# A fused attention and mixture-of-experts block on one core: stores of the routed rows merged, ScalarE and TensorE orders changed

## The chip, the cores and the metric

One Trainium2 chip, one of its cores. The metric is the device time of one execution in microseconds. The kernel before took 139.57 us (median of 3 runs, 137.28 to 140.03).

## The reference

Input x is 32 sequences of 64 tokens with 128 features; ctx has the same shape.

```python
x = x + attention(layernorm(x), ctx, ctx)   # 16 heads of 8; xPos rotation, decay mask, no softmax;
                                            # a norm per head, times silu(layernorm(x) @ g_w.T + g_b),
                                            # then @ out_w.T + out_b
x = x + ffn(layernorm(x))

def ffn(x):                                 # 8 experts, hidden size 512, one expert for each token
    scores = softmax(x @ Wg + bg)
    top = argmax(scores); weight = scores[top]
    h = silu(x @ W1[top] + b1[top])
    return (h @ W2[top] + b2[top]) * weight
```

## The kernel before

All 2,048 tokens are handled in 16 tiles of 128 (TILES), in eight attention units of two tiles (UNITS). Each engine has its own instruction list, in an order written out by hand, and the engines meet at semaphores. There is no planner.

**Attention loop.** In unit m, TensorE makes the scores (L1027), VectorE multiplies them by the causal mask in two halves (L719), and TensorE forms the products with the values, two halves of 32 small matmuls (L1048). ScalarE splits the next rotated q into four masked planes (split_q, L455), copies the values into strips (L467), and adds the even heads from the product banks (even_heads, L495); VectorE then adds the odd heads (L727) and frees the banks for the next products. GpSimd forms the sums of the rotated parts (L340 to L359) and adds the gate's bias (L365). ScalarE's loop is at L553.

**Closing.** GpSimd squares the results (L379); TensorE takes means per head (head_variances, L1065), ScalarE takes roots (L516), VectorE inverts them, GpSimd scales the gate (L385), TensorE transposes it (turn, L1078), VectorE multiplies (L774), and TensorE projects (start_x1 L1091, project_out L1098). ScalarE copies the new x out (L522), VectorE makes statistics (L781 to L791), and GpSimd and ScalarE normalise (L393, L617). ScalarE loads a table of functions when it changes to Sqrt, Exp or Silu (L583, L613, L625).

**Routing.** VectorE chooses the expert of each token (L797 to L810) and its weight (L819 to L821). Two matmuls rank the tokens (L1204, L1205), VectorE makes slots from the ranks, VectorE and ScalarE build one-hot matrices tile by tile ("lanes", L874 and L632 to L635; ScalarE has the last ACT_LANES of them), and 16 matmuls (L1216) turn them into the order by which tokens are gathered. VectorE goes on to the list of (tile, expert) pairs, 23 of them (L879 to L903).

**Rows.** The normalised token, the new x (128 numbers each) and nine weights (eight and a zero) make one row of ROW = 265 numbers in the DRAM tensor token_rows. SP stores the first 256 numbers in five parts as they come (PARTS, L313), and the nine weights of each token go in two separate stores from their own tile, one from SP (L320) and one from ScalarE (L623). GpSimd waits for all of them and for the order, then gathers 16 tiles (L426) and, at the end, scatters them (L431).

**Experts.** For each pair TensorE runs a first layer (L1243), ScalarE silu (L647) and TensorE a second layer (L1251); VectorE copies the pair's first weights (L922) and adds results (L932, L940). turn_rows transposes a gathered tile (L1229).

keep_warm(n) (L969) issues n matmuls of 512 columns whose results are not used.

## Time and profile before

| | |
|---|---|
| median of 3 runs | 139.57 us (137.28 to 140.03) |
| profiled execution | 137.79 us, span 136.0 us |
| TensorE matmuls busy | 113.6 us, 84% |
| VectorE busy | 83.9 us, 62% |
| ScalarE busy | 77.0 us, 57% |
| GpSimd busy | 76.1 us, 56% |
| mean granted TensorE clock | 0.925 of full speed |
| DMA moved | 16.05 MB |

The span runs from the first to the last instruction; the rest of the execution's time lies around it. A share of busy time is a mean over stages that have different limits, and an engine's matmul time includes the junk matmuls. The granted clock is given as a part of 2.4 GHz. Times of rows are in microseconds from the start of the span.

### The profile page before, as it was taken

What the parts mean: (1) busy time and instruction counts of PE and PEld (TensorE: products, weight loads), DVE (VectorE), ACT (ScalarE), POOL (GpSimd) and SP (SyncE); (2) the same over time, 40 slices, a digit from 0 to 9 for tenths busy, and PEclk for the clock granted to TensorE, in tenths of its full rate; (3) what the DMA queues carried; (4) which work ended last, traced back from release to release, by engine and by line L of the source; (5) the groups of instructions that cost most, each with busy time, mean ns of one, the idle gap of its engine ahead of it and who ended that gap; (6) DMA issues with size and microseconds to landing.
All of it is one profiled execution on the core that took longest, in us unless ns stands there. A gap on an engine that the chain in (4) does not pass through costs nothing.

```text
span 136.0 us, 4395 instructions
## 1 busy us (share of the span) xinstructions
PE 113.6 (84%) x1437; PEld 93.3 (69%) x1440; DVE 83.9 (62%) x244; ACT 77.0 (57%) x231; POOL 76.1 (56%) x99
## 2 busy tenths in 40 slices
PE   6999979989995989999037928999999999999820
PEld 2687757667764669996013306899999999999710
DVE  0088799989997366399987420366566555566310
ACT  0427956897889857646687000546655666666500
POOL 4064348879999955408700078777724566545540
PEclk9999999999999999999955595599999999999995
DMA  4998059112200007998889114343430101111110
GB/s 118 266 324 250 27 167 284 45 46 82 82 2 0 5 5 225 403 415 350 309 177 139 22 40 119 88 120 81 119 85 24 39 24 39 39 41 46 39 39 0
DMA packets 13173, 16.05 MB, mean 118 GB/s; under 512 B 3936, under 2 KB 9824, under 8 KB 13152
## 3 DMA queue, kind: packets, MB, share of 16 engines
q1 hardware_dynamic: 10112, 12.09, 28.5%
q0 software_dynamic: 1280, 3.22, 8.4%
q10 hardware_dynamic: 1760, 0.47, 1.5%
q8 instruction: 12, 0.20, 0.6%
q14 instruction: 9, 0.07, 0.2%
HBM read 11.24 MB, written 3.22 MB: 106 GB/s over the span
## 4 chain that ended last, share of the span: by engine, by line
PE 55%; DVE 12%; POOL 11%; DMA 8%; issue 7%; ACT 3%; SPq 1%; ACTq 0%; POOLq 0%; DVEq 0%
PE product_banks L1251 15%; PE bank_y L1243 9%; PE score_banks L1243 8%; DMA token_rows<-rows 5%; PE score_banks L1027 3%; PE bank_y L969 3%; POOL k_parts L340 3%; PE product_banks L1048 2%; DVE stats L781 2%; POOL rstd L374 2%; DMA got_rows<-token_rows,indices 2%; DVE sim L719 2%; POOL q_sum L359 2%; POOL gate L365 2%; POOL k_sum L352 2%
## 5 line engine op out<-in xcount | busy, mean ns | idle before, releaser
L1251 PE MATMUL product_banks<-w_all,squares 128*128 x184 | 25.1, 280 | 0.7 <-ACT squares L647 0.7
L426 POOL DMA_INDIRECT got_rows<-token_rows,indices x16 | 16.6, 1038 | 16.0 <-DMA token_rows<-rows 11.4
L431 POOL DMA_INDIRECT out<-got_rows,indices x16 | 16.5, 1030 | 15.4 <-DVE got_rows L940 15.4
L647 ACT ACTIVATE squares<-bank_y,b_all 128x128 f32<-128x128 f32 x48 | 13.7, 368 | 19.7 <-PE bank_y L1243 19.7
L1251 PEld LDWEIGHTS product_banks<-w_all,squares 128*128 128x128 f32 x184 | 22.9, 196 | 0.9 <-issue 0.9
L719 DVE TENSOR_TENSOR sim<-score_banks,cst 128x1024 f32<-128x1024 f32 x16 | 19.5, 1216 | 2.9 <-PE score_banks L1027 2.8
L940 DVE SCALAR_TENSOR_TENSOR got_rows<-product_banks,got_rows 128x128 f32 x23 | 8.1, 351 | 16.6 <-PE product_banks L1251 16.6
L647 ACT ACTIVATE squares<-score_banks,b_all 128x128 f32<-128x128 f32 x44 | 12.6, 368 | 8.4 <-PE score_banks L1243 8.4
L455 ACT ACTIVATE q_heads<-q_sum,cst 128x256 f32<-128x256 f32 x30 | 13.5, 500 | 5.6 <-POOL q_sum L359 5.6
L1243 PE MATMUL bank_y<-gate,w_now 128*128 x96 | 13.7, 289 | 0.5 <-DVE gate L927 0.5
L969 PE MATMUL bank_y<-warm 128*128 128x512 bf16 x27 | 11.2, 570 | 3.4 <-DVE slot_bits L863 2.1
L1243 PEld LDWEIGHTS bank_y<-gate,w_now 128*128 128x128 f32 x96 | 12.5, 203 | 0.8 <-issue 0.8
L1243 PE MATMUL score_banks<-gate,w_now 128*128 x88 | 12.6, 290 | 0.3 <-DVE gate L927 0.3
L1048 PE MATMUL product_banks<-sim,strips 64*32 64x128 f32 x512 | 10.8, 275 | 2.2 <-ACT strips L467 1.1
L1243 PEld LDWEIGHTS score_banks<-gate,w_now 128*128 128x128 f32 x88 | 11.5, 204 | 0.7 <-issue 0.7
L1048 PEld LDWEIGHTS product_banks<-sim,strips 64*32 64x32 f32 x512 | 6.7, 106 | 6.6 <-issue 3.4
L922 DVE COPY w_now<-w_all 128x512 f32 x23 | 9.7, 423 | 2.0 <-issue 2.0
L1027 PE MATMUL score_banks<-q_heads,k_sum 32*64 32x256 f32 x256 | 9.2, 386 | 1.4 <-DVE sim L719 1.2
L352 POOL TENSOR_TENSOR k_sum<-k_parts 128x256 f32<-128x256 f32 x8 | 5.9, 742 | 7.5 <-DVE k_parts L692 7.0
L932 DVE SCALAR_TENSOR_TENSOR got_rows<-b_all,got_rows x23 | 8.1, 352 | 2.5 <-issue 1.5
L969 PEld LDWEIGHTS bank_y<-warm 128*128 128x128 bf16 x28 | 3.3, 132 | 8.4 <-issue 4.6
L393 POOL TENSOR_SCALAR rows<-rows,rstd,shift 128x128 f32<-128x128 f32 x12 | 5.3, 452 | 5.4 <-DVE shift L791 5.4
(170 smaller groups left out, 216.3 us busy)
## 6 DMA issues: line engine op xcount, KB each, us to landing
w_all<-in_w SPq DMA_DIRECT2D x8, 512.0 KB, 7.2
token_rows<-rows SPq DMA_DIRECT2D x3, 512.0 KB, 5.2
rows<-rows SPq DMA_DIRECT2D x10, 128.0 KB, 2.4
x_all<-in_x SPq DMA_DIRECT2D x4, 256.0 KB, 6.2
xT<-in_x_t SPq DMA_DIRECT2D x3, 256.0 KB, 5.1
ctxT<-in_ctx SPq DMA_DIRECT2D x3, 256.0 KB, 5.8
b_all<-in_b SPq DMA_DIRECT2D x1, 512.0 KB, 10.5
token_rows<-rows SPq DMA_DIRECT2D x2, 256.0 KB, 7.1
```

The source lines that it names most:

```text
L352: pool.tensor_tensor(k_sum[m % 2][:, :], k_parts[:, 0, :], k_parts[:, 1, :], ALU.add).then_inc(k_summed, 1)
L426: pool.indirect_dma_start(out=got_rows[:, t, :], out_offset=None, in_=token_rows[:, :], in_offset=bass.IndirectOffsetOnAxis(ap=indices[:, ...
L431: pool.indirect_dma_start(out=out[:, :], out_offset=bass.IndirectOffsetOnAxis(ap=indices[:, t:t + 1], axis=0), in_=got_rows[:, t, D:2 * D] ...
L455: last = nc.scalar.activation(q_heads[m % 2][:, g, :], q_sum[m % 2][:, :], ACT.Copy, scale=head_mask[:, g:g + 1])
L647: last = nc.scalar.activation(hiddenT[r][:, c, :], h_bank[:, P * c:P * c + P], ACT.Silu, bias=b1_all[:, bass.ds((v & (EXPERTS - 1)) * HC + ...
L719: nc.vector.tensor_tensor(sim[j][:, :, :].rearrange("p r (g i) -> p r g i", i=SEQ), score_banks[:, :, UNIT * j:UNIT * j + UNIT].rearrange( ...
L922: nc.vector.tensor_copy(w1_now[r][:, :], w1_all[:, bass.ds(experts[i] * HIDDEN, HIDDEN)]).then_inc(w1_copied, 1)
L969: mm(where, warm[:, 0:P], warm[:, :], start=True, stop=True)
L1027: last = mm(score_banks[SEQ * b:SEQ * b + SEQ, r, UNIT * j:UNIT * j + UNIT], k_sum[m % 2][rows_of, keys], q_heads[m % 2][rows_of, :, queries],
L1048: last = mm(out_of, strips[m % 2][keys, at:at + Q], sim[j][keys, r, heads * SEQ * s:heads * SEQ * s + heads * SEQ], start=(s == 0), stop=( ...
L1243: last = mm(hidden_banks[r][:, P * c:P * c + P], w1_now[r][:, P * c:P * c + P], slotT[:, bass.ds(tiles_at[i], P)], start=True, stop=True)
L1251: last = mm(y_banks[r][:, 0:D], hiddenT[r][:, c, :], w2_all[:, bass.ds(experts[i] * (HC * D) + c * D, D)], start=(c == 0), stop=(c == HC - 1))
```

## The change

The nine weights of a token are now written straight into its row on chip (the tile rows is one number wider, and GpSimd zeroes its last number late, once the q and k copies that share the space are used). Rows are stored once, whole, in three stores after the weights are known: two from SP (tiles 0 to 3 and 4 to 7) and one from ScalarE (tiles 8 to 15). In ScalarE's loop even_heads comes ahead of split_q from unit 3 on, and even_heads of unit 6 ahead of the Sqrt table. TensorE's closing order and the junk matmuls around it change, and ScalarE gets five lanes in place of six.

```diff
--- before.py
+++ after.py
@@ -52,7 +52,7 @@
 
 
 STRIPS = 2
-ACT_LANES = 6
+ACT_LANES = 5
 DVE_LANES = [(0, 4), (4, 8), (8, TILES - ACT_LANES)]
 SW = GH * HD // STRIPS
 
@@ -130,7 +130,7 @@
         head_rstd = sb("head_rstd", [P, TILES, HEADS])
         attn = sb("attn", [P, TOKENS])
         third_q_parts = attn[:, 0:2 * UNIT].rearrange("p (s n) -> p s n", s=2)
-        rows = sb("rows", [P, TILES, 2 * D + EXPERTS])
+        rows = sb("rows", [P, TILES, ROW])
         rows_flat = rows[:, :, :].rearrange("p t f -> p (t f)")
         qk = [rows_flat[:, 4 * UNIT * b:4 * UNIT * b + 4 * UNIT].rearrange("p (s n) -> p s n", s=2) for b in range(SWAPS)]
         stats2 = sb("stats2", [P, TILES, 6])
@@ -146,7 +146,6 @@
         power_sum = sb("power_sum", [P, TILES])
         best_rank = sb("best_rank", [P, TILES])
         top_weight = sb("top_weight", [P, TILES])
-        expert_weights = sb("expert_weights", [P, TILES, EXPERTS + 1])
         rank_of_top = sb("rank_of_top", te)
         chosen = sb("chosen", te, BF16)
         counts_to = sb("counts_to", [P, EXPERTS, TILES])
@@ -232,9 +231,9 @@
         converted, chosen_done, ranks_done, tiles_done, lanes_done = map(
             sem, ("converted", "chosen_done", "ranks_done", "tiles_done", "lanes_done"))
         inverse_done, indices_done, pairs_known = map(sem, ("inverse_done", "indices_done", "pairs_known"))
-        weights_reset, slot_split, lane_step, act_lanes_done = map(
-            sem, ("weights_reset", "slot_split", "lane_step", "act_lanes_done"))
-        rows_out, weights_out = map(sem, ("rows_out", "weights_out"))
+        weights_reset, counted, slot_split, lane_step, act_lanes_done = map(
+            sem, ("weights_reset", "counted", "slot_split", "lane_step", "act_lanes_done"))
+        rows_out = sem("rows_out")
         got = [sem(f"got{t}") for t in range(TILES)]
         scattered = sem("scattered")
         slotT_done, slotT_copied, w1_copied = map(sem, ("slotT_done", "slotT_copied", "w1_copied"))
@@ -304,22 +303,12 @@
             sp.dma_start(b2_all[:, :], b2.partition_broadcast(P)).then_inc(expert_w_in, 16)
 
             row_tiles = token_rows.rearrange("(t p) r -> p t r", p=P)
-            def store_rows(g):
+            sp.wait_ge(weight_done, 1)
+            sp.wait_ge(weights_reset, 3)
+            for g in range(POOL_GROUPS - 1):
                 first, end = PARTS[g]
-                if g < POOL_GROUPS:
-                    sp.wait_ge(xn2_done, g + 1)
-                else:
-                    sp.wait_ge(late_xn2_done, g - POOL_GROUPS + 1)
-                sp.dma_start(row_tiles[:, first:end, 0:2 * D], rows[:, first:end, 0:2 * D]).then_inc(rows_out, 16)
-
-            for g in range(POOL_GROUPS):
-                store_rows(g)
-            half = TILES // 2
-            sp.wait_ge(weight_done, 1)
-            with nc.allow_non_contiguous_dma(reason="a few weights per token"):
-                sp.dma_start(row_tiles[:, 0:half, 2 * D:ROW], expert_weights[:, 0:half, :]).then_inc(weights_out, 16)
-            for g in range(POOL_GROUPS, len(PARTS)):
-                store_rows(g)
+                sp.wait_ge(xn2_done, g + 1)
+                sp.dma_start(row_tiles[:, first:end, :], rows[:, first:end, :]).then_inc(rows_out, 16)
 
 
         @block.gpsimd
@@ -329,7 +318,6 @@
             for r in range(2):
                 pool.memset(strips[r][:, :], 0.0).then_inc(strips_zeroed, 1)
             pool.memset(minus_half[:, :], -0.5).then_inc(halves_set, 1)
-            pool.memset(expert_weights[:, :, EXPERTS:EXPERTS + 1], 0.0).then_inc(weights_reset, 1)
             pool.memset(lead_step[:, EXPERTS - 1:EXPERTS], float(PACK * PAIRS)).then_inc(weights_reset, 1)
             pool.memset(edges[:, 0, 0:1], 0).then_inc(weights_reset, 1)
 
@@ -415,13 +403,15 @@
                 square(g)
             for g in range(len(PARTS)):
                 scale_gate(g)
+            pool.wait_ge(k_multiplied, UNITS - 3)
+            pool.wait_ge(q_rotated, UNITS)
+            pool.memset(rows[:, :, ROW - 1:ROW], 0.0).then_inc(weights_reset, 1)
             for g in range(POOL_GROUPS):
                 normalise2(g)
 
             last_row = pool.to_reg(TOKENS - 1)
             pool.wait_ge(indices_done, 1)
-            pool.wait_ge(rows_out, 16 * len(PARTS))
-            pool.wait_ge(weights_out, 32)
+            pool.wait_ge(rows_out, 16 * POOL_GROUPS)
             for t in range(TILES):
                 pool.indirect_dma_start(out=got_rows[:, t, :], out_offset=None, in_=token_rows[:, :],
                                         in_offset=bass.IndirectOffsetOnAxis(ap=indices[:, t:t + 1], axis=0),
@@ -551,7 +541,8 @@
             copy_qk(4)
             close_gate(0)
             for m in range(2, UNITS - 1):
-                split_q(m + 1, range(GH // 2))
+                if m == 2:
+                    split_q(m + 1, range(GH // 2))
                 if m == UNITS - 3:
                     act.wait_ge(w_route_done, 1)
                     act.wait_ge(av_done, 2 * m)
@@ -563,6 +554,8 @@
                     nc.scalar.activation(out_wide[:, D:WIDE], product_banks[:, 0, UNIT:UNIT + EXPERTS], ACT.Copy
                                          ).then_inc(out_route_copied, 1)
                 even_heads(m - 1)
+                if m >= 3:
+                    split_q(m + 1, range(GH // 2))
                 if m <= UNITS - 3:
                     copy_values(m, bank_y)
                 else:
@@ -580,8 +573,8 @@
                 close_gate(m - 1)
             close_gate(UNITS - 2)
             close_gate(UNITS - 1)
+            even_heads(UNITS - 2)
             nc.scalar.activation(unused[:, 1:2], warm[:, 0:1], ACT.Sqrt)
-            even_heads(UNITS - 2)
             head_roots(0)
             square_unit(UNITS - 2)
             head_roots(1)
@@ -617,11 +610,13 @@
                     last = nc.scalar.activation(rows[:, t, 0:D], rows[:, t, D:2 * D], ACT.Identity,
                                                 bias=shift2[:, t:t + 1], scale=rstd2[:, t:t + 1])
                 last.then_inc(late_xn2_done, 1)
-            half = TILES // 2
             act.wait_ge(weight_done, 1)
-            with nc.allow_non_contiguous_dma(reason="a few weights per token"):
-                act.dma_start(token_rows.rearrange("(t p) r -> p t r", p=P)[:, half:TILES, 2 * D:ROW],
-                              expert_weights[:, half:TILES, :]).then_inc(weights_out, 16)
+            act.wait_ge(weights_reset, 3)
+            act.wait_ge(xn2_done, POOL_GROUPS)
+            act.wait_ge(late_xn2_done, len(PARTS) - POOL_GROUPS)
+            first = PARTS[POOL_GROUPS - 1][0]
+            act.dma_start(token_rows.rearrange("(t p) r -> p t r", p=P)[:, first:TILES, :], rows[:, first:TILES, :]
+                          ).then_inc(rows_out, 16)
             nc.scalar.activation(unused[:, 2:3], warm[:, 0:1], ACT.Silu)
 
             late = TILES - ACT_LANES
@@ -818,7 +813,7 @@
                 dve.wait_ge(weights_reset, 3)
                 chain(nc.vector.tensor_reduce(power_sum[:, tiles], powers[:, tiles, :], AX.X, ALU.add))
                 chain(nc.vector.reciprocal(top_weight[:, tiles], power_sum[:, tiles]))
-                nc.vector.tensor_tensor(expert_weights[:, tiles, 0:EXPERTS], chosen[:, tiles, :],
+                nc.vector.tensor_tensor(rows[:, tiles, 2 * D:2 * D + EXPERTS], chosen[:, tiles, :],
                                         top_weight[:, tiles].unsqueeze(2).broadcast_to(te), ALU.mult
                                         ).then_inc(weight_done, 1)
 
@@ -854,8 +849,9 @@
             dve.wait_ge(ranks_done, 1)
             ranks = hidden_banks[0][:, 0:P].rearrange("p (t e) -> p t e", e=EXPERTS)
             counts = hidden_banks[1][:, 0:P]
-            chain(nc.vector.tensor_tensor_scan(counts_to[:, :, :].rearrange("p e t -> p (e t)"),
-                                               const("ones"), counts, 0.0, ALU.mult, ALU.add))
+            nc.vector.tensor_tensor_scan(counts_to[:, :, :].rearrange("p e t -> p (e t)"),
+                                         const("ones"), counts, 0.0, ALU.mult, ALU.add).then_inc(counted, 1)
+            dve.wait_ge(counted, 1)
             chain(nc.vector.tensor_tensor(place[:, :, :], ranks, counts_to[:, :, :].rearrange("p e t -> p t e"), ALU.add))
             chain(nc.vector.tensor_tensor(place_chosen[:, :, :], place[:, :, :], chosen[:, :, :], ALU.mult))
             with nc.allow_low_precision(reason="one whole number under 2048 and seven zeros"):
@@ -1162,33 +1158,29 @@
                     pe.wait_ge(gv_copied, UNITS)
                     keep_warm(2, bank_y)
                     head_variances(0)
-                    keep_warm(2, bank_y)
+                    head_variances(1)
                 if m != 1:
                     products(m, 0)
-            head_variances(1)
             products(UNITS - 1, 1)
             pe.wait_ge(sim_done, 2 * UNITS)
             pe.wait_ge(out_route_copied, 1)
+            head_variances(2)
             start_x1(0)
-            head_variances(2)
-            start_x1(1)
-            keep_warm(2, score_banks[:, 3, :])
             turn(0)
             head_variances(3)
+            start_x1(1)
             turn(1)
             head_variances(4)
             start_x1(2)
-            pe.wait_ge(ret_done, UNITS)
-            keep_warm(2, product_banks[:, 1, :])
+            turn(2)
             project_out(0, 0)
             project_out(1, 0)
+            turn(3)
             start_x1(3)
-            turn(2)
+            turn(4)
             project_out(2, 1)
             project_out(3, 1)
-            turn(3)
             start_x1(4)
-            turn(4)
             project_out(4, 2)
             start_x1(5)
             project_out(5, 2)
@@ -1196,7 +1188,7 @@
             project_out(6, 3)
             start_x1(7)
             project_out(7, 4)
-            keep_warm(8, bank_x)
+            keep_warm(17, bank_x)
 
             pe.wait_ge(chosen_done, 1)
             chosen_cols = chosen[:, :, :].rearrange("p t e -> p (t e)")
@@ -1204,8 +1196,10 @@
             mm(hidden_banks[0][:, 0:P], before_ones[:, 0, :], chosen_cols, start=True, stop=True)
             mm(hidden_banks[1][:, 0:P].rearrange("p (e t) -> p e t", e=EXPERTS), before_ones[:, 1, :],
                chosen[:, :, :].rearrange("p t e -> p e t"), start=True, stop=True).then_inc(ranks_done, 1)
+            pe.wait_ge(counted, 1)
+            keep_warm(4, score_banks[:, 1, :])
             pe.wait_ge(slot_split, 1)
-            keep_warm(4)
+            keep_warm(5)
             pe.wait_ge(tiles_done, 1)
             for t in range(TILES):
                 for c, (first, end) in enumerate(DVE_LANES):
@@ -1216,7 +1210,7 @@
                 last = mm(y_banks[0][:, 0:TILES], in_lane[:, t, :], in_tile[:, t, :],
                           start=(t == 0), stop=(t == TILES - 1))
             last.then_inc(inverse_done, 1)
-            keep_warm(12)
+            keep_warm(10)
 
 
             pe.wait_ge(expert_w_in, 160)
@@ -1254,6 +1248,7 @@
 
             for i in range(2):
                 load_pair(i)
+                keep_warm(3, score_banks[:, 1, :])
             turn_rows(0)
             first_layer(0, 0)
             turn_rows(1)
```

## Rows read from the trace of the kernel before

**Rows 1.** The chain of waits, 69 to 90 us: start, duration, what.

```profile
69.22 0.36 SPq L320
...
70.25 7.38 DMA token_rows<-rows
...
78.52 3.10 DMA got_rows<-token_rows,indices
...
82.67 2.06 PE bank_y L1243 x8
...
87.53 1.30 PE product_banks L1251 x8
...
88.94 0.89 PE bank_y L1243 x8
```

**Rows 2.** Windows (span, busy by engine, PEclk, DMA share, GB/s), 64 to 88 us.

```profile
64.50:68.20 3.70, 0.00 (x1) 0.00 (x0) 3.39 (x13) 2.65 (x6) 2.60 (x6) 0.94 0.88 306
67.80:78.00 10.20, 6.83 (x31) 2.60 (x32) 7.51 (x31) 5.61 (x14) 0.00 (x0) 0.50 0.69 114
78.00:81.40 3.40, 0.88 (x4) 0.20 (x2) 0.86 (x2) 0.00 (x0) 2.27 (x2) 1.00 0.14 40
81.40:88.30 6.90, 5.80 (x24) 5.13 (x25) 1.58 (x5) 1.72 (x7) 5.38 (x6) 0.51 0.38 102
```

**Rows 3.** Windows of the stores; three issues (start, time); issue to landing of five.

```profile
64.50:66.00 1.50, 0.00 (x1) 0.00 (x0) 1.36 (x8) 1.46 (x3) 1.50 (x4) 1.00 1.01 354
...
69.50:75.50 6.00, 3.84 (x23) 1.56 (x24) 5.10 (x23) 4.29 (x10) 0.00 (x0) 0.50 0.86 107
75.50:77.50 2.00, 2.00 (x6) 0.76 (x5) 0.90 (x3) 0.00 (x0) 0.00 (x0) 0.50 0.05 7
...
63.59 3.90 SPq L313 DMA_DIRECT2D token_rows<-rows  x3
...
DMA to landing us min/median/max: 4.9/6.0/7.4
```

**Rows 4.** Timeline (start, duration, instruction, idle before), end of unit 6.

```profile
40.34 0.67 PE L1048 MATMUL product_banks<-sim,strips 64*32 64x128 f32 x32
...
41.22 0.91 ACT L455 ACTIVATE q_heads<-q_sum,cst 128x256 f32<-128x256 f32 x2 [0.28 <-POOL q_sum L359]
...
42.09 0.46 ACT L495 ACTIVATE ret_sum<-product_banks,cst 128x256 f32<-128x256 f32 x1
```

**Rows 5.** Timeline, the last unit.

```profile
45.25 3.03 POOL L379 TENSOR_TENSOR squares<-retT 128x512 f32<-128x512 f32 x3
...
45.40 0.67 PE L1048 MATMUL product_banks<-sim,strips 64*32 64x128 f32 x32
...
45.75 1.28 ACT L583 ACT_TABLE_LOAD   x1
...
47.15 0.46 ACT L495 ACTIVATE ret_sum<-product_banks,cst 128x256 f32<-128x256 f32 x1
...
48.05 1.22 DVE L719 TENSOR_TENSOR sim<-score_banks,cst 128x1024 f32<-128x1024 f32 x1
```

**Rows 6.** The chain of waits, 49 to 56 us.

```profile
49.21 0.99 PE bank_y L1065 x8
50.21 0.60 PE product_banks L1048 x32
...
55.87 0.93 PE score_banks L1098 x8
```

**Rows 7.** Timeline, junk, inverse and pair list; last, a wait (total, times, longest).

```profile
62.83 1.67 PE L969 MATMUL bank_x<-warm 128*128 128x512 bf16 x7
...
74.14 0.33 PE L1216 MATMUL product_banks<-in_tile,in_lane 128*128 128x16 f16 x6 [0.55 <-ACT in_lane L635]
...
76.31 0.18 DVE L903 TENSOR_SCALAR pair<-pair_sum 128x23 int32<-128x23 f32 x1
...
DVE w_now L922 <- issue: 2.0, 2, 1.6
```

## The prediction, made before the changed kernel was run

> **What bounds the kernel now.** I read the chain of waits first. Ahead of the experts it runs through one transfer: the last store of rows goes out right behind the weights' store at 69.22, lands at 77.63, the gather starts at 78.52, and the first gathered tile reaches TensorE 3.10 us later [rows 1]. All else that the gather needs is ready sooner: the matmuls that invert the order end at 74.47 and the pair list at 76.49 [rows 7]. So before 78.52 the end is set by when the weights are known and by how long the stores take after that. Behind it the chain is TensorE alone, at 0.89 us per layer of a pair; but the first two first layers took 2.06 each and the first second layer 1.30 [rows 1].
>
> The windows say why. TensorE's granted clock is 1.00 until the engine has stood idle from 64.5 to 68.2; then it is 0.50 (1.2 of 2.4 GHz) until junk matmuls have run up to 78.0, 1.00 while the engine is again nearly idle (0.88 us busy of 3.40), and 0.51 from 81.4 to 88.3, on real work [rows 2]. Full-speed pieces from the first transpose to the end of the first second layer (two transposes and copies at about 0.75, three layers at 0.89) sum to 4.1 us; they took 7.16 (81.67 to 88.83). The low clock costs **3.1 us** here, and nothing between 68 and 78, where only junk and slack work runs.
>
> **The change, part by part.** The sum is against the profiled execution, 137.79 us (span 136.0 plus 1.79). The median of the runs is 139.57: this execution lies 1.8 below it, near the lowest, which I read as others having had the low clock for longer.
>
> *Even heads ahead of the next planes (ScalarE).* In unit 6 the planes wait for q_sum, and even_heads starts at 42.09 behind them, though the products that it reads were done at 41.01 [rows 4]. VectorE stands for it, so that wait of 1.1 goes. But four planes (two pairs of 0.91) and a value copy (0.4, an estimate from the 0.46 of even_heads, an operation of the same shape) now follow even_heads: with a small copy ahead of it, 41.15 + 0.46 + 2.2 = 43.8 for the planes that release the scores, which start by the timeline at 44.3. Gain 0.4; in the units before it, the planes wait for GpSimd's sums, which the change does not touch, so I add nothing. Bounds: 0 and 1.1.
>
> *Even heads ahead of the Sqrt load.* The products of unit 6 end at 46.07, but ScalarE loads a table (1.28) and runs even_heads only at 47.15; the last mask runs at 48.05 behind it [rows 5]. Moved up, it starts 1.1 us sooner, 1.5 with the first gain. What is late next is GpSimd's squares: the second ends at 47.27 (45.25 + 2 x 1.01), and head_variances(1) (0.99) now stands ahead of the last unit's products (2 x 0.60). So these end at about 49.4 instead of 50.81: 1.4.
>
> *PE's order.* From the end of those products to the first project_out took 5.06 us [rows 6]. Two junk pairs leave (0.38 and 0.43 exposed in that stretch), turn(2) comes in (0.45): 0.4 less, and turn(2) no longer stands among the later projections. Together 1.8; VectorE's statistics and choice follow in a fixed sequence. I take **1.7** for the time at which the weights are known: 67.5 instead of 69.2. Bounds 0.6 (the wait moves to GpSimd's squares and the ScalarE roots) and 2.6 (turn(2) counts as well).
>
> *Weights in the rows.* 2,048 pieces of 36 bytes go, and their two stores. They are what the queues chewed on: 107 GB/s at a DMA share of 0.86 from 69.5 to 75.5, against 354 GB/s at a share of 1.01 for rows of 1,024 bytes alone [rows 3]. But the 1.57 MB of the first three stores, hidden before, now wait for the weights too: 2,048 x 1,060 bytes = 2.17 MB in three stores. SP issues two (0.4 each) and ScalarE one (0.46, beside them). Start: the first store was issued at 63.59, and rows moved from 64.5 on: 0.87 to 0.9. Movement: 2.17 MB at 354 GB/s, 6.13. Tail to the full semaphore: the quickest store took 4.9 from issue, less 0.87 and 1.5 of movement is 2.5; the last bytes of before trickled until about 77, 0.7 ahead of the landing [rows 3]. I take 1.9, nearer to the store's own figure. Then 0.9 until the gather issues, as from 77.63 to 78.52 [rows 1]. 67.5 + 0.87 + 6.13 + 1.9 + 0.9 = 77.3, against 78.5: **1.2 earlier**. Nothing else is queued behind SP's new wait. ScalarE's store, its wait on GpSimd's rows (which end 1.7 earlier too, ahead of 67.5) and the Silu load delay its five lanes by nothing new.
>
> The Trainium skill, in "DMA: Bandwidth & Descriptors" (Anatomy of one DMA), fits a software-queue transfer by 2.0 us plus bytes at 436 GB/s. For 2.17 MB that is an estimate of 7.0 us against my 8.9, and 131.6 us in place of 133.5. The trace disagrees with the rate for these stores: 354 GB/s with the engines full.
>
> *Lanes, memset, counted, junk.* ScalarE loses one lane of six (0.31) and a sixth of the last pass (0.14), VectorE's third lane instruction grows by 0.13. The cover is the rows' landing, at 76.4 by the sum above and so 4 us behind the inverse; uncovered it would be a gain of 0.3. GpSimd's memset stands where GpSimd waits for VectorE's shift2; it would cost its own length if that wait were gone. The wait on counted replaces another. Junk at the high clock costs 0.21 to 0.24 each [rows 7]: 17 bridge 3.6 us from about 60.7, so the idle stretch before the ranks shrinks from 3.7 to some 2 us; 4 + 5 fill the wait for slots. Their cover is TensorE's slack; at the low clock (0.43 each) ten of them end 2.2 us later, still before the gathered rows.
>
> **Clock at the experts.** The inverse ends near 72.3, ten junk matmuls at 74.5, the pair list is known at 74.3, a load_pair costs up to 1.6 (the wait ahead of the first w_now copy [rows 7]), and two bursts of 0.64 carry TensorE to about 77.1. The first tile comes at 77.3 + 3.1 = 80.4. If the clock holds at 1.00 over those 3.3 us, the 3.1 us come back.
>
> **The rivals.**
> A (forecast): 1.2 from the path and 3.1 from the clock: 137.79 - 4.3 = **133.5**. For it: no stretch ahead is as idle as that from 64.5 to 68.2. Chance 0.42.
> B: the clock falls again at the first tile. For it: in before, 2.8 us of standing ahead of 81.67 was enough to fall, although the clock had just risen [rows 2]. Only the 1.2 us remain: **136.6**. Chance 0.36. This is what the Trainium skill's "TensorE: Matmul & The Clock Gate" (HAM oscillation) describes: waits on DMA between bursts put the array back to half rate, so the next burst starts cold. The granted clock of this trace agrees.
> C: the stores eat the closing gain. Closing gives 0.6 and the tail is 2.5: gather at 79.1, 0.5 later, the clock as before: **138.3**. Against it: the small pieces really go. Chance 0.14.
> D, slower: rows of 1,060 bytes, all at once and from two queues, do not reach the rate of the 1,024-byte stores. In B's place, 296 GB/s already eats the 1.2 us; at 170 GB/s (between the 354 and the 107 of [rows 3], nearer to the latter) movement takes 12.8 us, 6.7 more: **143.3**. It counts as slower from about 180 GB/s down. Against it: the pitch of the rows in memory was already 1,060 bytes at 354 GB/s. Chance 0.08.
>
> **The numbers.** A measurement can tell about 2% here: 136.8 and 142.4 are the bounds around 139.57. A lies below 136.8 (0.40 of 0.42); B straddles it, 0.20 of 0.36, since some executions keep the low clock longer, as the distance of 1.8 us between profile and median shows; C is within 2%. Faster 0.60, same 0.32, slower 0.08. The range takes A down to a closing gain of 2.6 with a tail of 0.7 (0.9 and 1.2 less: 131.4) and up through B to C's middle: 138.2. The likeliest case alone: 131.4 to 135.
>
> **What would show it.** Last mask at 46.5 instead of 48.05; the products behind it ending at 49.4; the first store issued near 67.5; 340 to 360 GB/s for 6 us behind it; gather issue at 77.3; granted clock 1.00 from the first junk to the end, and the first two first layers at 0.89. B shows as 0.50 from about 80 on. Wrong altogether would be: DMA below 296 GB/s after the issue, scores of the last unit not earlier than 44.3, or the index path (inverse, pair list) ending behind the landing.

## The result, and the profile after

The changed kernel took 139.94 us (median of 4, 139.25 to 141.71) against 138.43 for the kernel before (median of 4, 137.20 to 140.03): ratio 1.021, interval 1.016 to 1.026. It is slower, by 1.6 to 2.6%, and above the stated range. The ratios leave disturbed executions out, and an execution whose clock fell in the closing can be among those; so the spread of all executions stands beside the ratios below. The profiled execution took 139.71 us, span 137.9: 1.9 more than the one before. Rows are again microseconds from the start of the span, and line numbers are those of each kernel itself.

The chain of waits of the changed kernel, from the closing to the first layers (it answers to [rows 6] and [rows 1]):

```profile
45.88 1.06 PE bank_x L1061 x8
46.95 1.00 PE bank_y L1061 x8
47.95 1.21 PE product_banks L1044 x64
49.16 1.82 PE score_banks L1061 x8
50.98 1.09 PE score_banks L1087 x4
52.07 0.85 PE bank_x L1074 x4
...
58.15 1.41 PE score_banks L1094 x8
...
70.92 0.38 SPq L311
71.34 8.80 DMA token_rows<-rows
80.19 0.85 issue
81.04 3.04 DMA got_rows<-token_rows,indices
...
85.13 2.07 PE bank_y L1237 x8
...
87.92 2.00 PE score_banks L1237 x8
89.93 0.89 PE product_banks L1245 x8
```

Up to 49.16 it runs ahead: the last products end there, against 50.81 before and 49.4 forecast. Then TensorE's work takes about twice its time: head_variances(2) 1.82 where head_variances(1) had taken 1.00, start_x1 1.09 where it had taken 0.56 to 0.66 in the kernel before. The first project_out starts at 58.15, not at 55.87 as before, and the weights' stores go out at 70.92 instead of 69.22.

The windows of the changed kernel (span, busy by engine in the order of [rows 2], granted clock, DMA share, GB/s) name the cause:

```profile
44.00:49.00 5.00, 4.20 (x121) 3.33 (x114) 3.58 (x5) 4.31 (x14) 4.34 (x6) 0.98 0.01 3
49.00:59.00 10.00, 10.00 (x50) 9.91 (x46) 4.19 (x8) 3.85 (x13) 3.98 (x6) 0.50 0.88 334
59.00:69.00 10.00, 9.72 (x69) 7.49 (x68) 8.19 (x49) 6.24 (x19) 5.37 (x12) 1.00 0.36 141
...
71.50:78.50 7.00, 6.17 (x34) 2.49 (x33) 5.87 (x25) 3.80 (x9) 0.00 (x0) 0.76 1.01 304
...
73.00:76.50 3.50, 3.31 (x25) 1.49 (x23) 3.35 (x16) 2.31 (x7) 0.00 (x0) 0.56 1.06 335
...
83.30:90.00 6.70, 5.05 (x22) 4.37 (x23) 1.58 (x5) 1.14 (x4) 5.17 (x6) 0.52 0.40 107
```

and the same windows of the kernel before show 1.00 where it matters:

```profile
44.00:49.00 5.00, 4.11 (x107) 2.75 (x108) 2.78 (x4) 4.09 (x12) 4.28 (x5) 1.00 0.01 3
49.00:59.00 10.00, 9.95 (x123) 9.26 (x110) 5.27 (x14) 6.04 (x21) 4.48 (x5) 1.00 0.73 267
```

TensorE's granted clock is 0.50 (1.2 GHz) for ten microseconds of real closing work, from 48.8 to 59.0. In 49 to 59 the engine ran 50 matmuls; experiment 8 runs 89 there in the same order at the full clock. (The 123 of the kernel before are no measure: 47 of them are small products that the changed kernel has done by then.) The clock fell although the engine was shown busy 4.20 of the 5.00 us around and ahead of the fall, as much as before (4.11). The store window of [rows 3] has its answer in the fourth and fifth rows: 304 and 335 GB/s at a DMA share of 1.01 and 1.06.

**Where the 1.9 us are.** Weights 1.70 later (70.92 against 69.22). From the weights' stores to the gather 10.12 us against 9.30: 0.82 for the merged stores. Together the gather starts 2.52 later (81.04 against 78.52). From there to the end 56.9 against 57.5: 0.6 less. 1.70 + 0.82 - 0.6 = 1.9. This compares one profiled execution with one, and the middle term spreads: from the weights' stores to the gather the twelve traces with the seven stores of before measured 8.6 to 11.2 us (median 9.2), the seven traces with the three merged ones 9.8 to 10.3 (median 10.1).

### The profile page after: what moved, and what is told of

Its sections match the earlier page's. It is cut to its first block, busy times and chain, and to the rows that moved or that the text cites. A ratio compares the mean times of both kernels' runs of the same rounds, so it can differ in the third digit from the quotient of the medians.

```text
span 137.9 us, 4418 instructions
## 1 busy us (share of the span) xinstructions
PE 118.7 (86%) x1449; PEld 97.2 (70%) x1452; DVE 84.1 (61%) x244; ACT 76.4 (55%) x230; POOL 76.0 (55%) x99
## 4 chain that ended last, share of the span: by engine, by line
PE 52%; POOL 16%; DMA 13%; issue 7%; DVE 6%; SPq 2%; ACT 1%; ACTq 0%; POOLq 0%; DVEq 0%
PE product_banks L1245 15%; PE bank_y L1237 9%; PE score_banks L1237 8%; DMA token_rows<-rows 6%; POOL k_parts L328 5%; DMA xT<-in_x_t 4%; POOL gate L353 3%; PE score_banks L1087 3%; POOL k_sum L340 3%; PE score_banks L1061 2%; POOL rstd L362 2%; DMA got_rows<-token_rows,indices 2%; PE score_banks L1094 2%; PE product_banks L1044 2%; PE score_banks L1223 2%
## 5 line engine op out<-in xcount | busy, mean ns | idle before, releaser
L642 ACT ACTIVATE squares<-bank_y,b_all 128x128 f32<-128x128 f32 x48 | 13.7, 369 | 20.3 <-PE bank_y L1237 20.3
L1237 PE MATMUL bank_y<-gate,w_now 128*128 x96 | 13.7, 289 | 0.5 <-DVE gate L923 0.5
L965 PE MATMUL bank_y<-warm 128*128 128x512 bf16 x23 | 8.6, 517 | 1.6 <-DVE warm L665 1.2
L923 DVE COPY gate<-score_banks 128x128 f32<-128x128 f32 x16 | 4.5, 282 | 6.9 <-PE score_banks L1223 6.5
```

The lines of the kernel that those rows point to most:

```text
L642: last = nc.scalar.activation(hiddenT[r][:, c, :], h_bank[:, P * c:P * c + P], ACT.Silu, bias=b1_all[:, bass.ds((v & (EXPERTS - 1)) * HC + ...
L965: mm(where, warm[:, 0:P], warm[:, :], start=True, stop=True)
L1237: last = mm(hidden_banks[r][:, P * c:P * c + P], w1_now[r][:, P * c:P * c + P], slotT[:, bass.ds(tiles_at[i], P)], start=True, stop=True)
```

## The experiments

The first question is whether the clock (theory K) or the stores (theory S) carry the loss, and later how much the junk ahead of the experts is worth (G). Each ratio is to the kernel before on the same chip; between experiments the chips differ (the median of the kernel before lay between 136.16 and 137.16 on them).

**1. The changed kernel with the three lost pairs of junk back in its order (close_junk).**

```diff
                     head_variances(0)
+                    keep_warm(2, bank_y)
                     head_variances(1)
...
             start_x1(0)
+            keep_warm(2, score_banks[:, 3, :])
             turn(0)
...
             turn(2)
+            pe.wait_ge(ret_done, UNITS)
+            keep_warm(2, product_banks[:, 1, :])
             project_out(0, 0)
```

> The changed kernel with the three pairs of junk matmuls that the closing order lost put back into the new order (one pair between head_variances(0) and (1), one ahead of turn(0), one ahead of project_out(0)). Theory K, the closing clock: in the changed kernel the granted clock is 0.50 from 49 to 59 us, in the middle of the closing, because TensorE works too little ahead of it; the stretch from the last unit's products to the first project_out took 8.8 us in place of 5.1. With the junk back the clock stays at 1.00, the weights are known at about 67.5 instead of 70.9, and the time is 3 to 3.5 us below the changed kernel: about 136.3, ratio to before about 0.985. Theory S, the stores: the loss lies in storing 2.17 MB behind the weights (landing 9.2 us after them, before 8.4), and in what TensorE's order itself costs; the junk then changes nothing: about 139.5, ratio 1.01 to 1.02.

137.73 (10 executions, 136.43 to 140.76), ratio 1.007 (1.001 to 1.012). 1.5 points come back (about 2 us), where K had forecast 3 to 3.5 us. In its profiled execution (139.01) the clock still fell, for a shorter time, from 48.3 to 55.1. One window of TensorE alone (span, its busy time, granted clock, DMA share, GB/s):

```profile
54.00:58.00 4.00, 4.00 (x31) 0.87 1.00 386
```

against 0.50 over those four microseconds in the changed kernel. So this junk is not enough in every execution.

**2. The changed kernel with TensorE's closing order of before (old_close).** The edit puts back the lines from `if m == UNITS - 1` to project_out(7, 4), junk included.

> The changed kernel with TensorE's closing order of before, from the last unit to project_out(7), junk included. K: the same as with the junk put back, within 0.5 us, since the order itself matters little: about 136.5, ratio 0.985; clock 1.00 from 45 to 68 us. S: 139 to 139.5, ratio 1.01.

137.44 (11 executions, 135.90 to 142.81), ratio 0.999 (0.994 to 1.004). With the order and its junk undone the 2% is gone. The execution that was profiled is the 142.81 one, and in it the clock falls under the old order too, from 48.4 to 62.0 (windows of TensorE alone, columns as in experiment 1):

```profile
54.00:58.00 4.00, 4.00 (x19) 0.50 1.03 388
58.00:62.00 4.00, 4.00 (x17) 0.50 1.00 401
```

The kernel before has such executions itself: of the 108 that were run beside these experiments 17 took 139.7 to 141.4 at a mean clock of 0.902 to 0.904, the others 138.8 at most. None of the 17 has a trace, so it is not shown where their clock was low, nor that the old order needs ScalarE's new one in order to fall.

**3. The stores alone, on the kernel before (stores_only).** SP and ScalarE store whole rows behind weight_done, VectorE writes the weights into rows, GpSimd's memset moves.

> The kernel before with the stores' part of the change alone: weights written into the rows, three whole stores behind the weights, GpSimd's memset. K: the landing comes 0.8 us later behind the same weights' time, so 139.2, ratio 1.006 (1.00 to 1.01). S: the stores carry the loss: 140.5, ratio 1.015 or more. The prediction of before had 0.5 us less behind the weights (8.9 against its own 8.4 was counted with an earlier start of 1.7): 138.9.

138.56 (10 executions, 136.97 to 140.15), ratio 1.009 (1.004 to 1.015): a real cost, and less than half of the loss. The chain:

```profile
68.39 0.38 SPq L311
68.81 8.88 DMA token_rows<-rows
...
78.57 3.12 DMA got_rows<-token_rows,indices
```

10.18 us from the weights to the gather, against 9.30.

**4. ScalarE's order alone (act_only).** even_heads ahead of split_q from unit 3 on, and ahead of the Sqrt load.

> The kernel before with ScalarE's part alone: even_heads ahead of the next planes from unit 3 on and ahead of the Sqrt table. The last mask moves from 48.05 to about 46.1, the last products, behind which TensorE's old order stands, from 50.8 to about 49.2. K: this gain of 1.5 us reaches the weights and the end: about 137.0, ratio 0.99, unless the clock falls in the closing here too. S: the gain is lost on TensorE's order: 138.4, ratio 1.00.

136.75 (10 executions, 135.12 to 143.50), ratio 0.993 (0.987 to 0.999). A gain of 0.7%, with two executions of ten at 142.6 and 143.5 whose mean clock was 0.88; the others had 0.925 to 0.937.

**5. TensorE's closing order alone, without the junk it drops (close_only, close_again).**

> The kernel before with TensorE's new closing order alone, without the junk that it dropped; ScalarE's order, stores and all other junk as before. K: with junk gone the clock falls between 46 and 50 us in most executions and the closing runs at half speed: 139.5 to 140.5, ratio 1.015 to 1.025. S, and the rival that the fall needs ScalarE's new order too: the order by itself gives about 0.5 to 1 us: 136.5, ratio 0.995.

> The kernel before with TensorE's new closing order alone, again, for more executions: K: ratio 1.015 to 1.03 with its slow executions at a mean clock of 0.89 to 0.915, where the closing ran at 0.50; order_first, with three more junk matmuls, gave 0.995. Rival: the first four executions were bad luck, ratio 1.00.

First 139.30 (4 executions), ratio 1.023 (1.012 to 1.034); then 136.66 (10 executions, 135.65 to 141.63), ratio 0.997 (0.993 to 1.002). The two differ by how many long executions they hold: of the 14 six took 139.2 to 141.6 at a mean clock of 0.891 to 0.915, and eight took 135.7 to 137.6 at 0.921 to 0.925; the kernel before had two of 21 above 139 beside them. The order by itself costs nothing that shows in the eight (the rival O, named later, finds no support here either); without its junk long executions become frequent. The forecast of K, most executions, was too strong.

Two of the eight have a trace. At 136.42 the clock stayed at 1.00 through the closing; at 137.62 (close_again) it fell there after all, from 50.3 to 57.2 (columns as in the windows of the changed kernel):

```profile
44.00:49.00 5.00, 4.50 (x113) 3.54 (x114) 2.78 (x4) 4.50 (x15) 4.08 (x5) 1.00 0.00 0
49.00:59.00 10.00, 9.89 (x85) 9.69 (x86) 4.74 (x10) 4.53 (x16) 4.43 (x5) 0.66 0.83 306
```

So a mean clock of 0.924, and a time among the shorter ones, don't say that the clock held.

**6. The changed kernel once more (after_again).**

> The changed kernel once more, for how often the clock falls in its closing. The median of the runs with the junk put back was 137.73, of the old closing 137.44, of the kernel before 137.16 (135.6 to 141.42). K: the changed kernel falls in nearly every execution: 139.5 to 140, few runs under 138, ratio 1.015 to 1.025. S: it spreads as the others do, with its median near 138.5.

140.05 (4 executions: 134.58, 138.84, 141.27, 142.82). Of the changed kernel's eight executions, here and in the result, seven took 138.8 to 142.8. The profiled one, 141.27, fell from 47.3 to 61.0, longer than the first (48.8 to 59.0). The eighth, 134.58 at a mean clock of 0.947, lies 1.1 above the forecast; it has no trace.

**7. Which junk (order_junk, order_first, order_mid).** The kernel before with TensorE's new order and: the three pairs; only `keep_warm(5, bank_y)` in place of `keep_warm(2, bank_y)` ahead of head_variances(0); only a pair between head_variances(0) and (1).

> The kernel before with TensorE's new closing order and the three pairs of junk kept in it; nothing else changed. Without the pairs it took 139.3 (ratio 1.023), with one execution of four at 136.4 in which the clock stayed at 1.00 through the closing. K: the pairs bring the usual time back: 136 to 137, ratio 0.99 to 1.00. Rival O, the order itself costs (head_variances(1) ahead of the last products, behind GpSimd's squares): ratio stays above 1.01.

> The kernel before with TensorE's new closing order, none of the three pairs of junk, and five in place of two junk matmuls ahead of head_variances(0), where TensorE waits for GpSimd's squares for 0.7 us. The order alone gave 1.023, with the three pairs 0.999. K1, any junk ahead of 48 us that fills idle time holds the clock: ratio 0.99 to 1.00. K2, the pair between the two head_variances is what matters: 1.015 to 1.025.

> The kernel before with TensorE's new closing order and one pair of junk, between head_variances(0) and (1). K1: part of the loss comes back, 1.00 to 1.01. K2: all of it does: 0.99 to 1.00. If the later pairs, ahead of turn(0) and of project_out(0), are what held the clock: 1.015 to 1.025 in this run and in the last.

135.82, ratio 0.999 (0.993 to 1.006); 136.51, 0.995 (0.990 to 1.000); 136.31, 0.993 (0.987 to 0.999). Ten executions each, none of the 30 above 138.1, where the order alone had six of 14 above 139 and the kernel before, on these two chips, ten of 56; all three profiled ones keep 1.00 to 66 us. Either place will do: K1, and of K2 only that the middle pair suffices, not that it is the one that matters.

**8. The changed kernel with three more junk matmuls (after_first).** The whole edit:

```diff
                     pe.wait_ge(gv_copied, UNITS)
-                    keep_warm(2, bank_y)
+                    keep_warm(5, bank_y)
                     head_variances(0)
```

> The changed kernel with one edit: five in place of two junk matmuls ahead of head_variances(0). They lie in TensorE's wait for the squares. K: the clock stays at 1.00 in the closing, and the changed kernel's 1.021 becomes 1.00 or below (0.995 to 1.005; after_warm, with more junk, gave 1.000). Rival: in the changed kernel the stores and the rest keep it at 1.01 and above.

135.19 (4 executions, 134.67 to 135.60), ratio 0.989 (0.982 to 0.996): 3.2 points below the changed kernel, by one changed number, and below K's forecast of 0.995 to 1.005. It has four executions, none long, against seven long ones of eight. Its windows, and then its chain of waits:

```profile
44.00:49.00 5.00, 4.74 (x118) 3.60 (x101) 3.67 (x5) 4.40 (x15) 4.34 (x5) 1.00 0.02 3
49.00:59.00 10.00, 10.00 (x89) 10.00 (x89) 7.46 (x30) 6.22 (x20) 4.37 (x8) 1.00 0.91 346
...
80.00:83.30 3.30, 3.00 (x14) 2.60 (x14) 0.99 (x4) 1.14 (x4) 2.69 (x3) 0.50 0.46 118
```

```profile
48.85 1.00 PE score_banks L1061 x8
49.85 0.56 PE score_banks L1087 x4
...
53.54 0.93 PE score_banks L1094 x8
...
65.82 0.38 SPq L311
66.25 8.43 DMA token_rows<-rows
...
75.57 3.08 DMA got_rows<-token_rows,indices
```

The same instructions at 1.00: the first project_out at 53.54, 4.61 sooner than in the changed kernel, and the weights at 65.82, 5.10 sooner. The larger count speaks for the same cause: the eight runs with five junk matmuls at this place (order_first, this one, and six below) have 63 executions, with either order of TensorE and either kind of store, and none took more than 138.1. At the experts the clock still falls, as the last of the windows shows: 0.50 from 80.0 to 83.3.

**9. The junk ahead of the experts (junk_only, act_warm, act_warm_again).** junk_only is the kernel before with the changed counts (17; 4 + 5; 10; 3 + 3). act_warm is the kernel before with ScalarE's order, five junk matmuls ahead of head_variances(0), and this:

```diff
             for i in range(2):
                 load_pair(i)
+            pe.wait_ge(rows_out, 16 * len(PARTS))
+            keep_warm(9, score_banks[:, 1, :])
             turn_rows(0)
```

> The kernel before with the changed junk ahead of the experts alone (17 in place of 8 ahead of the ranks, 4 + 5 around the slots, 10 behind the inverse, 3 behind each load_pair). The junk bridges from 62.5 to 66.1 and from 69.5 on, and TensorE stands only 2 us ahead of the ranks. Theory G (the clock ahead of the experts matters and this junk is not enough, as in the changed kernel, where TensorE stood 3.9 us for the first tile and the clock was 0.50 from 83.3 to 90.1): time as before, ratio 0.995 to 1.005. Rival H: with the clock at 1.00 up to the first tile it holds in part of the executions: ratio 0.985, about 135.5.

> The kernel before with ScalarE's new order, five in place of two junk matmuls ahead of head_variances(0) (TensorE stands there for 0.7 us), and nine more behind a wait for all rows stored, ahead of the first gathered tile; they take 1.9 us at the high and 3.8 at the low clock, and the tile comes 3.9 us after the rows. ScalarE's order alone gave 136.75, ratio 0.993, with 2 runs of 10 over 142. K: the clock falls in the closing in fewer executions. G: TensorE works until about 2 us ahead of the first tile, the clock stands at 1.00 there more often, and up to 3.1 us come back: 134 to 135, ratio 0.975 to 0.98. If neither holds, 136.75 again.

> The kernel before with ScalarE's order, five junk matmuls ahead of head_variances(0) and nine behind the stored rows, once more: 0.982 (0.975 to 0.989) in its first run, 134.2 us. The same again is expected; a value of 0.99 or more would say that its first interval was lucky.

junk_only 136.12 (5 executions), ratio 0.988 (0.979 to 0.997): the time is the rival H's, not G's. That it comes from the experts' clock is not shown: the profiled execution (137.20) still ran the first two first layers in 2.07 and 2.06, at 0.50. act_warm 134.21 (5), 0.982 (0.975 to 0.989), and again 135.20 (10, 133.46 to 137.14), 0.988 (0.981 to 0.995). Against ScalarE's order alone (0.993) that is 0.5 to 1.1 points, across chips and with overlapping intervals, for the five and the nine junk matmuls together. The second act_warm profile (133.46) keeps the clock at the first layers:

```profile
76.00:80.00 4.00, 3.83 (x14) 1.53 (x13) 0.97 (x3) 0.00 (x0) 3.04 (x3) 0.81 0.21 54
80.00:82.00 2.00, 1.26 (x9) 1.03 (x9) 0.50 (x2) 0.00 (x0) 1.39 (x3) 1.00 0.33 100
82.00:88.00 6.00, 5.97 (x49) 5.67 (x50) 3.42 (x11) 3.72 (x14) 4.78 (x5) 1.00 0.44 114
```

49 matmuls from 82 to 88, against 22 in 6.7 us of the changed kernel. In the first profile (136.04) the clock fell from 83.6 to 87.0, so nine is not safe either.

**10. All junk in, and the stores (after_warm, warm_oldstores, best_junk, rows_first).** after_warm is the changed kernel with the three pairs, the five and the nine. warm_oldstores is the same with the seven stores of before. best_junk adds the changed counts to act_warm. rows_first is best_junk with SP issuing the last rows ahead of its wait for the weights:

```diff
-            for g in range(POOL_GROUPS):
+            for g in range(len(PARTS)):
                 store_rows(g)
             half = TILES // 2
             sp.wait_ge(weight_done, 1)
...
-            for g in range(POOL_GROUPS, len(PARTS)):
-                store_rows(g)
```

> The changed kernel with the three pairs back, five junk matmuls ahead of head_variances(0), and nine more behind a wait for the stored rows. What is left of the change against it is its stores and its order. K with G: 135 to 135.5, ratio 0.985 to 0.99, one point above the kernel before with ScalarE's order and the same junk (0.982), the point being the stores (1.009 alone). Rival: the junk put in does not hold the clock in the closing where TensorE works on small matmuls: 137.7 as with the pairs alone.

> after_warm with the stores of before (five stores of rows, two of weights). If the merged stores are what keeps after_warm at 1.000: 0.985 to 0.99, 1.3 to 2 us below it. If they cost only the 0.9% that they cost alone: 0.991. If they cost nothing there, since the landing is not what the experts wait for: 1.000.

> The kernel before with ScalarE's new order, five junk matmuls ahead of head_variances(0), the changed kernel's junk ahead of the experts (17, 4 + 5, 10, 3 + 3) and nine more behind the stored rows; stores and closing order of before. ScalarE's order with the nine gave 0.982, the changed junk alone 0.988. G: the clock is at 1.00 from the start to the end in most executions and the two add up in part: 133.2, ratio 0.97 to 0.975. Rival: the first layers were already at full speed, nothing is left: 0.98.

> As best_junk, but SP issues the last two stores of rows ahead of its wait for the weights, so that they don't stand behind 36-byte pieces; before, those pieces kept the queues at 107 GB/s for 6 us. Theory W (the last rows behind the small pieces set the landing): the landing comes 1 to 2 us sooner than in best_junk, ratio 0.96 to 0.965. Rival: the small pieces set it by themselves, since 2,048 of them take as long wherever they stand: same as best_junk within 0.3 us.

after_warm 135.88 (10 executions, 134.25 to 137.06), ratio 1.000 (0.993 to 1.006), not the 0.985 to 0.99 forecast; why more junk gives no less than after_first (0.989, on another chip) is not shown. warm_oldstores 135.64 (10), 0.989 (0.983 to 0.996): the stores cost about 1 point here as they do alone, though the two ratios are from different chips. best_junk 135.14 (4), 0.989 (0.975 to 1.002): no sum of gains; too few executions to tell it from act_warm. rows_first 134.67 (10, 133.60 to 137.18), 0.995 (0.989 to 1.000), where 0.96 to 0.965 was forecast; that is no better than ScalarE's order alone. Theory W holds for the transfer: its gather starts 7.43 us after the weights' store went out at 68.42, that of best_junk, which differs in this edit alone, 8.73 after (69.64 to 78.37). The timeline of its GpSimd and TensorE (start, duration, in brackets the idle time ahead and what ended it):

```profile
75.85 1.27 POOL L424 DMA_INDIRECT got_rows<-token_rows,indices  x1 [9.42 <-DMA token_rows<-expert_weights]
...
76.50 3.44 PE L971 MATMUL score_banks<-warm 128*128 128x512 bf16 x15 [0.87 <-issue]
79.78 0.27 PE L1233 MATMUL score_banks<-to_x,got_rows 128*128 128x128 f32 x1
```

But part of the gain is not used: a tile takes 3.1 us from the gather and so is due at 78.95, and TensorE's own junk keeps it from the first transpose until 79.78. rows_first with less junk there was not run. Where only the stores differ, the merged ones are about a point behind, in both comparisons. The lowest ratios are those of act_warm (0.982 and 0.988), junk_only (0.988), after_first and warm_oldstores (0.989 each); no interval puts any of them 2% below the kernel before.

## Why the prediction was wrong

**Even heads: right, and more than forecast.** The last unit's mask was forecast at 46.5 and ran at 46.08; the scores ahead of it started at 42.99, not 43.9. Of the 0.9, 0.67 was there already when unit 6's even heads began: the products that they read ended at 40.35, not at 41.01. The prediction had put the units before at nothing; yet in every trace with ScalarE's new order these products start at 39.74 or sooner, in every one with the old at 39.97 or later. The planes took the 0.90 a pair that was counted.

**Ahead of the squares: right.** The last products were forecast to end at 49.4, behind GpSimd's squares and head_variances(1), and ended at 49.16.

**PE's order: this step failed.** It reads "Two junk pairs leave (0.38 and 0.43 exposed in that stretch)", a gain of 0.4 us with turn(2) coming in, and sets the weights at 67.5. The third pair that leaves, ahead of that stretch, it does not price at all, and order_mid shows that this pair alone suffices. The instructions' sum was even too careful: at the full clock they give 65.82 (after_first). But the step priced the junk by its length alone. What it held up was the clock of the 50 matmuls behind it; without it, the stretch from the last products to the first project_out took 8.99 us (49.16 to 58.15), against 4.69 in after_first (48.85 to 53.54), and the weights came at 70.92. The sentence in favour of A, that no stretch ahead is as idle as that from 64.5 to 68.2, looked for an idle engine. The engine that lost its clock was not idle but at work on small matmuls. The Trainium skill's "TensorE: Matmul & The Clock Gate" (Why this matters for your kernels) names standing gaps between bursts as what puts the clock back; by that alone the closing would have stayed at 1.00. The trace disagrees, with 4.20 of 5.00 us busy ahead of the fall. Cases B and C looked for a fall only at the experts; none of the four cases had one in the closing, and so the true result lay outside the range.

**The stores: the size was right, the comparison too kind.** 9.8 us were forecast from the weights to the gather (67.5 to 77.3) and 10.12 measured. The term itself was 0.5 above the 9.30 of before, and the traces show 0.82 (by the ratios 1% alone, and 1% with all the junk in). The forecast gain of 1.2 rested wholly on the closing. The windows of the changed kernel above show 304 GB/s from 71.5 to 78.5 and 335 in the middle of it, with the DMA engines full: a little under the 340 to 360 forecast, and no sign of D's 170. The Trainium skill's fit in "DMA: Bandwidth & Descriptors" (Anatomy of one DMA) is stated for one software-queue transfer, and the estimate of 7.0 us made with it does not carry over to these three stores, which the profile shows on hardware queues: the trace has 9.2 from SP's issue at 70.92 to the landing at 80.14.

The 36-byte pieces were slow to move (107 GB/s in their stretch) but only 74 KB in all, and the 1.57 MB of rows that used to travel before the weights were known now travel behind them.

**The experts' clock: B, as its rival text said.** It fell at 82.9, in a 3.9 us wait of TensorE for the first tile, and the first two first layers took 2.07 and 2.00. A's 3.1 us were not to be had with this junk: it ended near 80.3 and the tile came at 84.1.

**What stays open.** Why the same instructions keep the clock in one execution and lose it in the next is not shown. The traces in which the closing fell put the fall at 47.3 to 50.3, and its end at 55.1 to 62.0. For the executions without a trace a fall in the closing is only inferred, from a long time and a low mean clock, and close_again shows that the mean clock can miss one; two of the changed kernel's seven long executions had a mean clock of 0.925 and 0.935, no lower than that of the kernel before.

## What to carry to other kernels

Price a junk matmul by what runs behind it and not by its length: before taking one out, count the work that would run at half the clock. Put it where TensorE waits anyway, ahead of a stretch of small matmuls too, not only ahead of an idle one, and test it over ten executions, since the profiled one may be the lucky one. A transfer that is merged to be rid of small pieces must not drag along bytes that were already hidden.

## What the runs showed of the hardware

The modelled busy time of TensorE does not tell whether it keeps its clock. From 44 to 49 us it was shown busy 4.20 of 5.00 us in the changed kernel and 4.50 in close_again, and fell from 1.00 to 0.50 at 48.8 and 50.3; it was shown busy 4.11 in the kernel before and 4.34 in order_first, and stayed. In the changed kernel the work from 45.88 to the end of the products was 16 matmuls of 16 columns and 64 with 64 x 32 weights. With three more junk matmuls of 512 columns ahead of it (4.74) the clock stayed. A fall costs far more than the junk that avoids it: 4.3 us between the last products and the first project_out, against three junk matmuls in a wait. The longer the fall, the longer the execution: 6.9 us of it in the one of 137.62, 10.2 in that of 139.71, 13.7 in that of 141.27.
